# Attention heads of an attention-times-MoE kernel: another order of matmuls, softmax steps and weight splitting

**Trace summary.** How to read it: one execution, slowest core, us unless ns; L and a number is a source line. 1 busy time by engine, 2 the same in 40 slices (tenths; PEclk the granted TensorE clock), 3 DMA queues, 4 the chain that set the end, 5 groups by cost and what they waited for, 6 DMA issues and landing times.

```text
span 1311.4 us, 32168 instructions
## 1 busy us (share of the span) xinstructions
PE 1162.7 (89%) x8902; PEld 670.7 (51%) x8903; DVE 830.4 (63%) x2104; ACT 688.0 (52%) x1240; POOL 821.1 (63%) x672
## 2 busy tenths in 40 slices
PE   4889998888888888969999999999999999998555
PEld 3454335555555555535555555555555555555122
DVE  5537848888888888835555555555555555555677
ACT  2554207887788788864444444444444444443121
POOL 5644736888888888665666666666666665765000
PEclk9998999999999999989999999999999999999799
DMA  8348306988998898858899998989989898876675
GB/s 314 138 138 294 105 7 205 266 261 260 256 271 253 254 274 261 263 162 255 200 209 229 224 217 216 222 184 209 226 199 231 200 217 212 157 138 98 167 235 189
DMA packets 160808, 275.87 MB, mean 210 GB/s; under 512 B 22400, under 2 KB 89344, under 8 KB 156544
## 3 DMA queue, kind: packets, MB, share of 16 engines
q1 hardware_dynamic: 120832, 191.36, 46.1%
q0 software_dynamic: 39936, 84.05, 33.3%
HBM read 164.74 MB, written 110.40 MB: 210 GB/s over the span
## 4 chain that ended last, share of the span: by engine, by line
PE 71%; DVE 11%; issue 8%; DMA 4%; SPq 3%; ACT 1%; POOL 1%; DVEq 1%; ACTq 0%; POOLq 0%
PE bank L642 40%; PE bank L755 8%; PE bank L806 6%; PE bank L713 5%; PE bank L838 3%; PE bank L839 3%; DVE scratch L1291 2%; PE bank L737 2%; PE bank L825 2%; PE bank L724 1%; DMA scratch<-y_sum 1%; SPq L582 1%; DVE rows_f L1306 1%; DMA scratch<-x_parts,tok_idx 1%; DVE mn L1291 1%
## 5 line engine op out<-in xcount | busy, mean ns | idle before, releaser
L642 PE MATMUL bank<-xT_all,scratch 128*128 x2400 | 470.7, 338 | 2.9 <-issue 0.8
L1597 POOL DMA_INDIRECT y_sum<-scratch,row_idx x160 | 253.1, 1582 | 166.3 <-DVE scratch L1394 74.6
L642 PEld LDWEIGHTS bank<-xT_all,scratch 128*128 128x128 f16 x2400 | 223.5, 98 | 132.3 <-issue 11.1
L1291 DVE CUSTOM_DVE_ANT_0 scratch<-bank,scratch 128x1024 f32<-128x1024 f32 (+7 forms) x256 | 191.4, 757 | 56.1 <-PE bank L713 49.6
L980 ACT ACTIVATE scratch<-bank,k_bias 128x1024 f32<-128x1024 f32 (+7 forms) x256 | 185.6, 738 | 71.4 <-PE bank L737 70.6
L755 PE MATMUL bank<-scratch 128*64 128x128 f32 (+3 forms) x960 | 200.5, 434 | 11.6 <-ACT scratch L980 10.5
L1372 DVE SCALAR_TENSOR_TENSOR scratch<-scratch,bank 128x192 f32<-128x192 f32 x160 | 56.6, 354 | 242.2 <-ACT scratch L1031 242.2
L1588 POOL DMA_INDIRECT scratch<-x_parts,tok_idx x160 | 160.7, 1005 | 54.1 <-issue 30.9
L1026 ACT ACTIVATE scratch<-bank 128x1024 f16<-128x1024 f16 x160 | 163.8, 1024 | 55.1 <-PE bank L806 46.4
L1551 POOL DMA_INDIRECT slot_list<-o_all x128 | 140.3, 1096 | 35.1 <-issue 35.0
L1566 POOL TENSOR_SCALAR wT<-wT 128x512 f32<-128x512 f32 x64 | 97.5, 1524 | 53.2 <-ACT xT_all L975 52.7
(11 more groups left out here) (165 smaller groups left out, 1710.9 us busy)
## 6 DMA issues: line engine op xcount, KB each, us to landing
w_parts<-xT_all SPq DMA_DIRECT2D x29, 1280.0 KB, 5.7
xT_all<-w_parts SPq DMA_DIRECT2D x29, 768.0 KB, 5.9
xT_all<-w_parts SPq DMA_DIRECT2D x29, 512.0 KB, 7.6
wT<-in_L_ffn_w_gate_dram SPq DMA_DIRECT2D x32, 384.0 KB, 6.4
wT<-in_L_ffn_w_up_dram SPq DMA_DIRECT2D x32, 384.0 KB, 7.1
y_sum<-scratch SPq DMA_DIRECT2D x4, 2176.0 KB, 8.9
qk_parts<-scratch SPq DMA_DIRECT2D x64, 128.0 KB, 1.9
wT<-in_L_ffn_w_down_dram SPq DMA_DIRECT2D x32, 256.0 KB, 7.2
```

Of the source, the lines that this page charges most:

```text
L642: ins = pe.matmul(o, aT(i), b(j), start=first and k == 0, stop=last and k == 2, **kw)
L1291: dve.tensor_tensor_reduce(tb[:, at_:at_ + keys], s_[:, 0:keys], alibi[hh][:, S - keys:S], -1.0 / SS, 3.0e38, ALU.add, ALU.min, mn[:, i:i ...
L1597: pool.indirect_dma_start(y_sum[b % 2], bass.IndirectOffsetOnAxis(ap=row_idx[:, b:b + 1].bitcast(U32), axis=0), ysb[b % 4], None, compute_ ...
```

**Timings so far.**

| | before |
|---|---|
| median of 3 runs | 1312.2 us (1309.51 to 1315.16) |
| profiled execution | 1313.34 us, its span 1311.4 us |
| TensorE matmul busy | 1162.7 us, 89% of the span |
| VectorE busy | 830.4 us, 63% |
| ScalarE busy | 688.0 us, 52% |
| GpSimd busy | 821.1 us, 63% |
| mean granted TensorE clock | 0.979 of full speed |

**Reference program.**

```python
xn = _layernorm(x, axis=-1)
# attention, D=512, H=16, HD=32, two batches of 1024 tokens
scores = einsum('bqhd,bkhd->bhqk', q, k) * scale
scores = where(causal, scores + slopes * rel, NEG)
attn = softmax(scores, axis=-1)
s = einsum('bhqk,bkhd->bqhd', attn, v).reshape(b, s, d) @ out_w.T + out_b
# experts, E=32, K=8, I=192
h = silu(xn @ w_gate[e]) * (xn @ w_up[e])
acc = acc + h @ w_down[e] * w_e[:, None]
out = x + s * silu(acc)
```

**Patch.** On TensorE the transposed scores of steps 3 and 4 are issued before the value sums two steps behind them; from step 5 on they are again at most two ahead, and the plain scores s3 to s6 stand one value sum earlier than they did. The rows under q are turned earlier. On ScalarE the down weights are scaled in place after the second softmax step, gate and up are split after steps 3 and 6, the head bias comes after step 2 and no longer between two heads. GpSimd copies the scaled down weights to float16 and subtracts, in place of multiplying and subtracting. VectorE takes the sums of the head before out after the first row maximum, and splits gate and up after the second and third. The loads and stores of gate/up and of down are issued apart, down right after its own head's split.

```diff
-            def halves_made(heads):
-
-                sp.wait_ge(w16_lo, heads)
-                sp.wait_ge(wd16_lo, heads)
-
-            def store_weights(e, i):
-
-                sp.dma_start(w_tab[bass.ds(e, 1), :, :].rearrange("e p f -> p (e f)"), wslot[:, 1 + i, :])\
+            def store_gate_up(e, i):
+
+                sp.dma_start(w_tab[bass.ds(e, 1), :, 0:WD].rearrange("e p f -> p (e f)"), wslot[:, 1 + i, 0:WD])\
                     .then_inc(w_st[i], 16)
+
+            def store_down(e, i):
+
+                sp.dma_start(w_tab[bass.ds(e, 1), :, WD:NW].rearrange("e p f -> p (e f)"), wslot[:, 1 + i, WD:NW])\
+                    .then_inc(wd_st[i], 16)
 
...
-            def four_heads(g, next_expert, first, tail):
+            def four_heads(g, this_expert, first, tail):
 
                 for l, (hh, b) in enumerate(PAIR):
-                    n = g * NL + l
+                    n, i = g * NL + l, l % 2
                     if not (first and l == 0):
-                        halves_made(n)
+                        store_head(g * 2 + (l + 1) // 2 - 1, 1 - b)
+                        sp.wait_ge(w16_lo, n)
+                        if not (tail and l == NL - 1):
+                            load_gate_up(this_expert + l + 1 - (E if tail else 0), 1 - i)
                         if not (tail and l > 1):
-                            store_weights(next_expert + l - 2, 1 - l % 2)
-                        if not (tail and l == NL - 1):
-                            load_weights(next_expert + l - (E if tail else 0), 1 - l % 2)
-                        store_head(g * 2 + (l + 1) // 2 - 1, 1 - b)
+                            store_gate_up(this_expert + l - 1, 1 - i)
+                    sp.wait_ge(wd16_lo, n + 1)
+                    if not (tail and l > 0):
+                        store_down(this_expert + l, i)
+                    if not (tail and l > 1):
+                        load_down(this_expert + l + 2 - (E if tail or last_loop and l == NL - 1 else 0), i)
                     if not tail:
                         sp.wait_ge(st_full, n * QT + QT)
                         load_head(g + 1, l)
 
...
-                    for j in range(QT):
-                        if j < QT - 1:
-                            scores_t(n, l, j + 1)
+
+                    def ahead(*ks):
                         if more2:
-                            for k in ((0,), (1,), (), (2,), (), (3,), (4, 5), (6, 7))[j]:
+                            for k in ks:
                                 scores(n + 2, g2, l2, k)
-                        if more and j == 5:
-                            shift_rows(n + 1, l1)
-                        if more and j == QT - 1:
-                            scores_t(n + 1, l1, 0)
-                        values(n, l, j)
+
+                    scores_t(n, l, 1)
+                    ahead(0)
+                    values(n, l, 0)
+                    scores_t(n, l, 2)
+                    ahead(1)
+                    scores_t(n, l, 3)
+                    values(n, l, 1)
+                    scores_t(n, l, 4)
+                    ahead(2)
+                    values(n, l, 2)
+                    if more:
+                        shift_rows(n + 1, l1)
+                    scores_t(n, l, 5)
+                    ahead(3)
+                    values(n, l, 3)
+                    values(n, l, 4)
+                    ahead(4)
+                    scores_t(n, l, 6)
+                    ahead(5)
+                    scores_t(n, l, 7)
+                    values(n, l, 5)
+                    ahead(6)
+                    values(n, l, 6)
+                    ahead(7)
+                    if more:
+                        scores_t(n + 1, l1, 0)
+                    values(n, l, 7)
 
...
-                act.wait_ge(wraw_ld[i][(2, 3, 0, 1)[k]], half * (32 if k == 1 else 16) + (32 if k == 1 else 16))
+                act.wait_ge(wraw_ld[i][k], half * 16 + 16)
                 act.sem_inc(maxima_seen, 1)
                 if k == 0 and to > 0:
                     act.wait_ge(w_st[i], (half - skipped) * 16)
                     act.sem_inc(maxima_seen, 1)
-                to, raw = ((slot_d[to][:, 0, 0, :], wda_raw[i]), (slot_d[to][:, 1, 0, :], wdb_raw[i]),
-                           (slot_gu[to][:, :, 0, 0:I], wg_raw[i]), (slot_gu[to][:, :, 0, I:2 * I], wu_raw[i]))[k]
-                act.activation(to, raw, ACT.Copy, scale=SW).then_inc(wd16_hi if k < 2 else w16_hi, 1)
+                to, raw = ((slot_gu[to][:, :, 0, 0:I], wg_raw[i]), (slot_gu[to][:, :, 0, I:2 * I], wu_raw[i]))[k]
+                act.activation(to, raw, ACT.Copy, scale=SW).then_inc(w16_hi, 1)
+
+            def scale_down(g, l, k):
+
+                half, i, n = (g * 2 + l // 2), l % 2, 16 + 16 * k
+                act.wait_ge(wraw_ld[i][2 + k], half * n + n)
+                raw = (wda_raw[i], wdb_raw[i])[k]
+                act.activation(raw, raw, ACT.Copy, scale=SW).then_inc(wd_up, 1)
 
...
-                    for j in range(QT):
-                        softmax(n, l, j)
-                        if j in (3, 4, 5):
-                            split_hi(g, l, j - 3, to, skipped)
-                        if j == 6 and more:
-                            rows_under_q(n + 1, (l + 1) % NL)
-                    split_hi(g, l, 3, to, skipped)
-                    if more:
-                        lay_values(g * 2 + (hh + b), (l + 1) % NL)
+                    softmax(n, l, 0)
+                    softmax(n, l, 1)
+                    scale_down(g, l, 0)
+                    scale_down(g, l, 1)
+                    softmax(n, l, 2)
                     if b == 0 and not tail:
                         act.wait_ge(s_free, n * QT + (2 * QT + 1))
                         act.sem_inc(maxima_seen, 1)
                         head_bias(g * 2 + (hh + 2), hh)
+                    softmax(n, l, 3)
+                    split_hi(g, l, 0, to, skipped)
+                    softmax(n, l, 4)
+                    if more:
+                        rows_under_q(n + 1, (l + 1) % NL)
+                    softmax(n, l, 5)
+                    softmax(n, l, 6)
+                    split_hi(g, l, 1, to, skipped)
+                    softmax(n, l, 7)
+                    if more:
+                        lay_values(g * 2 + (hh + b), (l + 1) % NL)
...
-                        if back and k < 2:
-                            split_lo(n - 1, 1 - b, k, to)
-                        if back and k == 2:
+                        if back and k in (1, 2):
+                            split_lo(n - 1, 1 - b, k - 1, to)
+                        if back and k == 0:
                             take_output(n - 1, g * 2 + (l + 1) // 2 - 1, 1 - b)
...
             def split_down(n):
 
                 i, to = n % 2, n - (HEADS - WSLOTS) if n >= HEADS - WSLOTS else 1 + n % 2
+                if to > 0 and n > 1:
+                    pool.wait_ge(wd_st[i], sum(m % 2 == i for m in range(min(n, HEADS - WSLOTS))) * 16)
+                for k, raw in enumerate((wda_raw[i], wdb_raw[i])):
+                    pool.wait_ge(wd_up, n * 2 + k + 1)
+                    pool.tensor_copy(slot_d[to][:, k, 0, :], raw).then_inc(wd16_hi, 1)
                 for k, raw in enumerate((wda_raw[i], wdb_raw[i])):
                     pool.wait_ge(wd16_hi, n * 2 + k + 1)
-                    pool.tensor_scalar(raw, raw, SW, None, ALU.mult).then_inc(wd_up, 1)
-                    pool.wait_ge(wd_up, n * 2 + k + 1)
                     ins = pool.tensor_tensor(slot_d[to][:, k, 1, :], raw, slot_d[to][:, k, 0, :], ALU.subtract)
                 ins.then_inc(wd16_lo, 1)
```

More of the change, by code:

```diff
@@ L327, in attention_times_moe_kernel @@
         w_st = [sem(f"w_st{i}") for i in range(2)]
+        wd_st = [sem(f"wd_st{i}") for i in range(2)]
         x_hi = sem("x_hi")
@@ L482, in store_head, with load_gate_up @@
                     sp.dma_start(den_[:, :, odd, :], sums[HD:HD + 1, :, :]).then_inc(o_st[b], 16)
-            def load_weights(e, i):
+            def load_gate_up(e, i):
                 sp.dma_start(wg_raw[i], w_gate[bass.ds(e, 1), :, :].rearrange("e (c p) i -> p (e c) i", p=P))\
@@ L489, in load_weights, with load_down @@
                     .then_inc(wraw_ld[i][1], 16)
+            def load_down(e, i):
                 sp.dma_start(wda_raw[i], w_down[bass.ds(e, 1), 0:IA, :].rearrange("e p d -> p (e d)"))\
@@ L525, in four_heads @@
                         load_head(g + 1, l)
+            last_loop = False
             load_head(0, 0)
@@ L533, in _ @@
             for i in range(2):
-                load_weights(WSLOTS + i, i)
-            four_heads(0, WSLOTS + 1, True, False)
+                load_down(WSLOTS + i, i)
+                load_gate_up(WSLOTS + i, i)
+            four_heads(0, WSLOTS, True, False)
             with sp.Fori(0, H // 2 - 3) as g:
-                four_heads(g + 1, g * NL + (NL + WSLOTS + 1), False, False)
-            four_heads(H // 2 - 2, (H // 2 - 2) * NL + WSLOTS + 1, False, False)
```

(8 more changed lines are left out.)

**Predicted.** The prediction took the loop through VectorE to set the heads' pace, with TensorE's load and busy DMA queues bounding the rest. 32 heads x 0.7 = 22 us off 1312 gave 1290, say 1291 us, range 1274 to 1313.

**Effect.** Run time stayed within half a per cent, up by 0.42%.

| | before | after |
|---|---|---|
| median of 20 runs | 1311.15 us (1306.39 to 1315.16) | 1315.74 us (1309.07 to 1327.15) |
| profiled execution | 1313.34 us, span 1311.4 us | 1318.48 us, span 1316.3 us |
| value sums of the heads, first to last start | 199.2 to 577.7 us | 200.0 to 584.7 us |
| experts, first to last start of their projections | 587.5 to 1209.0 us | 591.7 to 1214.5 us |

The ratio after to before is 1.0042, with a 95% interval of 1.0027 to 1.0057: slower, by 4.6 us, where 21 us less was forecast. The heads took 384.7 us in place of 378.5; the experts, which the change leaves alone, only start later.

The account below looks back on a forecast made before the run.

Parts of the forecast that it names:

- the busy time of the engines and the DMA share: In the heads, per 60 us: TensorE busy 52.2 us, VectorE 49.9, ScalarE 48.9, GpSimd 51.2, DMA share 0.92; no engine full.
- The loop over VectorE sets the pace: In the heads, VectorE's wait for plain scores, 1.5 us a head, was the most that could come back.
- Half of VectorE's wait comes back, 0.7 us a head: In the 32 heads, half of VectorE's 1.5 us wait was expected back: 0.7 us a head, 22 us in all.
- only the plain scores s3 to s6 move up by one value sum: On TensorE in the heads, s3 to s6 would issue one value sum sooner, so VectorE waits less; no separate size.
- The busy DMA queues bound the rest: In the heads, busy DMA queues (share 0.92), with TensorE's load, would limit what remained; no time given.
- The way to a slower time: TensorE's in-order plain scores hold back transposed scores; VectorE's wait grows 0.7 us a head, giving 1334 us; slower: chance 0.17.
- GpSimd's copy gives no term of its own: In the heads, GpSimd's copy replacing a multiply adds no gain; its wait for ScalarE, 17.8 us in 300, has room.

**Why the prediction was wrong.**

**The main cause.** The changed kernel is slower because SyncE's queue, which issues the heads' loads and stores, became its slowest part: amid the heads it issued without a pause and without waiting for any engine, 12.7 us a head, against 12.1 us that a head took there before. Two details of the change did it. The weight stores were put behind the gate and up loads, and the one store was cut in two. With the stores ahead of the loads and in one, and the changed order kept on all other engines, the kernel ran at 0.9819 of the time before, and at 0.9827 with all of SyncE's transfers in their old order; with the stores ahead but in two at 0.9914; with one store behind the loads at 0.9991; as changed at 1.0042. Taking two 2 KB stores a head off the changed kernel's queue, at the same bytes, brought 0.986.

**The step that failed.** The prediction listed the busy time of the engines and the DMA share, found none full, and took this list as whole. Issuing transfers is not counted as busy, so the queue stood in no row, and its new order and the cut of the store got no term. The runs put one there: 1.0042 as changed against 0.9827 with the old queue, 2.1% or some 28 us more, set against the 1.7% or some 23 us that the new order on the engines gave. The prediction's sum had only the second, at 22 us.

**The loop over VectorE sets the pace**, it was said, in which VectorE waits for plain scores and TensorE for row maxima. For the kernel before it holds that the queue did not set it: with the two small stores taken off the queue the heads did not move (198.7 to 577.4 us, before 199.2 to 577.7). That it was VectorE's loop is not shown; the chain of waits there ran over TensorE more than over VectorE.

**Half of VectorE's wait comes back, 0.7 us a head.** The size came out, once the queue is out of the way. With one store issued first VectorE waited 19.6 us for plain scores in 280 us, 0.8 us a head, where the kernel before waited 34.1 us, 1.5 us a head; heads fell from 12.04 to 11.39 us on average, and the kernel by 1.8%, where 1.6% had been forecast. The mechanism is not proven by this: VectorE is busy for 10.1 us a head in both kernels, so its idle time must fall by whatever a head gets shorter, and ScalarE's and TensorE's idle time fell by as much or more. Nor did only the plain scores s3 to s6 move up by one value sum, as the prediction had it: in the code s2 stands one earlier too, and s3 two. In the changed kernel as it stands VectorE's wait grew instead, to 45.1 us in 280, or 2 us a head, while ScalarE stood 38.5 us before splitting gate weights until an old store had landed.

**The busy DMA queues bound the rest**, by their share of 0.92. This came near the right place with the wrong measure. The DMA share fell from 0.90 to 0.78 over 260 to 540 us while the issuing queue was full, and rose to 0.92 in the faster kernel with the store first. A share of 0.92 was no limit here; a full issuer was.

**The way to a slower time** was given as plain scores that hold back transposed scores on TensorE. The order on TensorE is the same in the kernel that runs at 0.9819, so it was not that.

**GpSimd's copy gives no term of its own.** This held: with the copy GpSimd is busy for 208 us of 280 in the kernel with one store first, where it was busy for 236 us before, and in the changed kernel it waits 52.3 us for ScalarE's scaling.

The Trainium skill, "DMA: Bandwidth & Descriptors", section "Issuing engines are not separate DMA queues", says that the time a sequencer needs to start a DMA is usually small beside the DMA itself. For a single transfer this trace agrees: the 768 KB store took 0.38 us to issue and 5.6 us to land. But seventeen issues a head on one queue, single ones from 0.3 us to over 1.4 us, add up to more than the engines need for a head, and the starting was what a head waited for.

**What to carry to other kernels.**

Before forecasting a better order of the engines, add up the issue rows of each DMA queue for one round of the loop, with the gaps between them, and put the sum beside the busy times. Here it filled 11.8 of 12.1 us, a sign that any change to this queue would tell. The sum is no fixed need, since issues are held for longer or shorter: with the same sixteen transfers in the same order, under the changed engines, a round took 11.4 us. When a transfer is cut or moved, ask what stands behind it in the same queue. Large stores put behind many-row loads, and a store cut in two, took away here what the engines had won; the large store ahead, or small stores joined, gave it back.

**What the hardware showed that was not expected.**

- Most issues took 0.3 to 0.5 us when little had been issued ahead of them. The smallest transfer, the 2 KB denominator store, took 0.70 us every time; joined with the 64 KB store of the sums, the two took 0.35 us. Why was not tried.
- An issue is held when much has been issued ahead of it: the same up load took 0.43 us behind one load and 1.25 us behind a store of 1,280 KB and a load. An issue more therefore cost less than its own time (0.25 us a head of 0.6 in the kernel before) and an issue less brought less. The Trainium skill, "Perfetto Trace Analysis", section "DMA Instruction — HWDGE (DVE, Sync)", speaks of a descriptor buffer, and of more descriptors being generated than fit in it. The held issues would go with that, but no run here shows the buffer or separates the number of rows from the bytes.
- Why the loads start slower than the store (2.0 us against 0.8 us to 300 GB/s) is not settled; their rows are shorter, 768 bytes against 10 KB, but row length was not varied.
- GpSimd copies 128x512 float32 to float16 in 0.63 us on average, where the multiplication of the same tile in place took 1.52 us. Its subtraction, with nothing changed in it, went from 1.17 to 1.43 us on average, though its median stayed at 1.16 us: 24 of 64 took 1.9 us. All of these ran while VectorE split gate or up weights, but so did 30 of the others.
- The granted TensorE clock, 1.00 (2.4 GHz) in the heads before, was 0.94 to 0.97 in the stretches between 260 and 500 us after the change: it fell five times to 1.2 GHz, for 3.4 us each. Each fall came within 2 us of the end of a pause of TensorE of 1.8 to 2.5 us, the five longest there. With the store first it was 1.00 from 260 to 540 us. So the stalls came first; what the falls cost in turn is not separated.
